# Gates of a gated attention block worked out per four batches, with ten slots for keys and queries and fewer operand copies

**Profiler page.** How to read it: one execution, slowest core, us unless ns; L and a number is a source line. 1 busy time by engine, 2 the same in 40 slices (tenths; PEclk the granted TensorE clock), 3 DMA queues, 4 the chain that set the end, 5 groups by cost and what they waited for, 6 DMA issues and landing times.

```text
span 470.0 us, 13531 instructions
## 1 busy us (share of the span) xinstructions
PE 368.0 (78%) x4268; PEld 267.1 (57%) x4268; DVE 379.1 (81%) x1169; ACT 310.6 (66%) x819; POOL 256.2 (55%) x264
## 2 busy tenths in 40 slices
PE   1657979887888889887988978898888888977711
PEld 1444757565666656665666656565656566655500
DVE  2531749999898969998899989798999989686983
ACT  4623748676867858685768778686877786564541
POOL 8042344748393636657393846466573939364432
PEclk9997989999998989998999999899999999898965
DMA  5934032333425241434325252503343241311121
GB/s 156 262 84 120 20 115 68 98 112 93 140 73 159 71 133 36 128 100 116 115 74 159 72 160 70 148 21 118 111 117 116 70 118 51 91 51 48 45 67 45
DMA packets 51085, 46.44 MB, mean 99 GB/s; under 512 B 12404, under 2 KB 46558, under 8 KB 51016
## 3 DMA queue, kind: packets, MB, share of 16 engines
q1 hardware_dynamic: 51016, 45.59, 33.2%
HBM read 27.80 MB, written 8.39 MB: 77 GB/s over the span
## 4 chain that ended last, share of the span: by engine, by line
SPq 31%; issue 29%; DVE 12%; PE 11%; DMA 9%; POOL 5%; ACT 1%; DVEq 0%; POOLq 0%
SPq L317 7%; SPq L319 6%; SPq L321 6%; PE qk_ps L1150 6%; DMA arg_rhs<-parts 5%; SPq L323 4%; SPq L278 4%; DVE neg_a L884 3%; PE arg_ps L1131 3%; DMA x_in<-x 3%; POOL parts L425 2%; DVE z_scale L996 2%; SPq L329 2%; DVE z_amax L990 1%; DVE lin L1022 1%
## 5 line engine op out<-in xcount | busy, mean ns | idle before, releaser
L1150 PE MATMUL qk_ps<-q_blk,kT 128*128 128x256 f32 (+1 forms) x512 | 110.5, 419 | 0.0
L469 POOL TENSOR_TENSOR y<-y,w_head 128x512 f32<-128x512 f32 x32 | 40.8, 1274 | 107.5 <-DVE y L981 107.5
L1150 PEld LDWEIGHTS qk_ps<-q_blk,kT 128*128 128x128 f32 (+1 forms) x512 | 70.1, 178 | 17.5 <-issue 4.0
L551 ACT ACTIVATE d_sb<-arg_ps 128x512 f32<-128x512 f32 x96 | 56.8, 591 | 34.4 <-PE arg_ps L1131 34.2
L830 DVE TENSOR_TENSOR c_sb<-d_sb,qk_ps 128x512 f32<-128x512 f32 x96 | 64.3, 669 | 9.7 <-PE qk_ps L1150 9.3
L1131 PE MATMUL arg_ps<-arg_rhs,arg_lhs 117*128 117x512 bf16 x96 | 39.8, 415 | 30.8 <-DMA arg_rhs<-parts 30.8
L1176 PE MATMUL u_ps<-c_sb,v_row 64*32 64x64 f32 (+1 forms) x2048 | 49.3, 224 | 8.8 <-DVE c_sb L830 8.8
L425 POOL TENSOR_SCALAR parts<-a_m 16x512 bf16<-16x512 f32 x16 | 9.8, 610 | 81.7 <-issue 62.3
L1176 PEld LDWEIGHTS u_ps<-c_sb,v_row 64*32 64x32 f32 (+1 forms) x2048 | 34.3, 107 | 22.6 <-DVE c_sb L830 11.3
L393 POOL TENSOR_TENSOR res<-res,lin 128x512 f32<-128x512 f32 x32 | 40.9, 1279 | 9.1 <-DVE lin L1022 9.1
L477 POOL TENSOR_TENSOR res<-res,y 128x512 f32<-128x512 f32 x32 | 41.1, 1285 | 7.5 <-DMA res<-x 5.3
(11 more groups left out here) (117 smaller groups left out, 912.3 us busy)
## 6 DMA issues: line engine op xcount, KB each, us to landing
x_in<-x SPq DMA_DIRECT2D x32, 256.0 KB, 3.2
c_in<-ctx SPq DMA_DIRECT2D x32, 256.0 KB, 3.8
q_blk<-qT SPq DMA_DIRECT2D x128, 64.0 KB, 2.6
res<-x SPq DMA_DIRECT2D x32, 256.0 KB, 2.9
out<-res SPq DMA_DIRECT2D x32, 256.0 KB, 2.4
arg_rhs<-c_rhs SPq DMA_DIRECT2D x2, 702.0 KB
arg_lhs<-parts SPq DMA_DIRECT2D x48, 4.0 KB, 2.1
arg_lhs<-parts SPq DMA_DIRECT2D x48, 8.0 KB, 1.8
```

Of the source, the lines that this page charges most:

```text
L469: pool.tensor_tensor(y_rows, y_rows, w_head[:, :].unsqueeze(1).to_broadcast([P, T, E]), ALU.mult).then_inc(y_weighted, 1)
L551: act.activation(d_sb[:, i], arg_ps[:, :, :], ACT.Exp).then_inc(exp_done[i], 1)
L1150: return pe.matmul(bank[keys, heads], kT[:, b.n0 % SLOTS, n, t, keys], q_blk[:, b.n0 % SLOTS, :, c:c + HALF], start=True, stop=True)
```

**Starting point.**

| what | value |
|---|---|
| time, median of 3 runs | 469.46 us (467.78 to 474.79) |
| the profiled execution | 472.86 us, span 470.0 us, granted TensorE clock 0.945 |
| busy | PE 78%, DVE 81%, ACT 66%, POOL 55% of the span |
| chain of waits | SyncE's queue 31%, issue 29%, DVE 12%, PE 11%, DMA 9%, POOL 5% |
| its largest lines | SyncE L317 7%, L319 6%, L321 6%, L323 5%, L278 4% (DMA issues); `qk_ps` L1150 6%; landing of `arg_rhs` 5% |
| copies into `arg_lhs` | 48 of 4 KB and 48 of 8 KB, median 2.1 and 1.8 us from issue to landing |
| first exponent matmul | starts at 41.4 us |
| `q_dec`, `k_dec` on POOL, 100 to 400 us | 658 and 610 ns each, 24 of each |
| `weigh_heads`, `residual`, `output` on POOL | 1,274, 1,290 and 1,277 ns each |

**Task.**

```python
log_fg = log_sigmoid(fgate_preact)                 # gates: [q, k, v] @ kernel + bias, per head
cs = cumsum(log_fg)
log_D = where(causal, cs[i] - cs[j] + igate[j], -inf)
max_log_D = max(log_D, over j)
D = exp(log_D - max_log_D)
C = (q @ k.T / sqrt(DH)) * D
h = (C / (maximum(abs(sum(C)), exp(-max_log_D)) + 1e-6)) @ v
x = x + tanh(g_xattn) * head_layernorm(h)
# ffn: layernorm(x), per-row int8 rounding, int8 matmul with rhs, scales back
x = x + tanh(g_ffn) * ffn(layernorm(x))
```

**Modification.**

- Gates are worked out for four batches (a quad) at a time; the gate tiles are twice as large (32 rows of `parts` and `a_m`, 16 before), and the gate chain starts four to five steps ahead.
- `c_in`, `q_row`, `qT` and `kT` have ten slots (four before), `q_blk` three (four before). The prologue has ten steps (five before), and loads, transposes and query rows run nine to twelve steps ahead.
- The exponent operands take 6 copies for a pair of batches (12 before). They wait for all three parts at once, and SyncE issues them at the end of its step, behind the store and the load of the residual. `arg_rhs` has four quarters, and LOW takes two matmuls.
- On GpSimd `decayed_q` and `decayed_k` move from the end of the step, three batches ahead, to between `weigh_heads`, `residual` and `output`, two ahead.
- The gate banks of `misc` alternate, and the waits that guard them change with them.

```diff
-SLOTS = 4
-AHEAD, BEHIND = 5, 3
+SLOTS = 4
+LONG = 10
+BLOCKS = 3
+QUAD = 4
+AHEAD, BEHIND = 10, 3
...
-                sp.wait_ge(part_done[p], pair_of(b).count())
+                for p in range(PARTS):
+                    sp.wait_ge(part_done[p], quad_of(b).count())
                 wait(sp, arg_made[HIGH1], b + -3)
-                rows = slice(ROW_A + p * 2 * NH, ROW_A + (p + 1) * 2 * NH)
-                quarters = parts[:, p, 0:S].rearrange("n (c j) -> n c j", j=HALF)
-                sp.dma_start(arg_lhs[rows, slot, LOW].rearrange("n (c j) -> n c j", j=HALF), quarters[:, 0::3])\
-                  .then_inc(arg_loaded[p][slot], 16)
-                sp.dma_start(arg_lhs[rows, slot, HIGH0:].rearrange("n g j -> n (g j)"), parts[:, p, 0:S])\
-                  .then_inc(arg_loaded[p][slot], 16)
-                sp.dma_start(arg_rhs[ROW_M + p:ROW_M + p + 1, slot].rearrange("o n g i -> o n (g i)"),
-                             parts[:, p, S:S + GROUPS * HALF]).then_inc(arg_loaded[p][slot], 16)
-                sp.dma_start(arg_rhs[ROW_M_UPPER + p:ROW_M_UPPER + p + 1, slot, :, LOW],
-                             parts[:, p, S + GROUPS * HALF:]).then_inc(arg_loaded[p][slot], 16)
+                for p in range(PARTS):
+                    sp.dma_start(arg_rhs[ROW_M + p:ROW_M + p + 1, slot].rearrange("o n g i -> o n (g i)"),
+                                 parts[heads, p, S:]).then_inc(arg_loaded[slot], 16)
+                rows = slice(ROW_A, ROW_A + PARTS * 2 * NH)
+                for half, quarter in ((0, 0), (1, UPPER_LOW)):
+                    sp.dma_start(arg_lhs[rows, slot, LOW, HALF * half:HALF * (half + 1)],
+                                 parts[heads, :, HALF * quarter:HALF * (quarter + 1)])\
+                      .then_inc(arg_loaded[slot], 16)
+                sp.dma_start(arg_lhs[rows, slot, HIGH0:].rearrange("n g j -> n (g j)"), parts[heads, :, 0:S])\
+                  .then_inc(arg_loaded[slot], 16)
...
             def step(k):                                  # SyncE
-                load_x(k + 7)
-                exponent_operands(k + 1, 1)
-                exponent_operands(k + 1, 2)
-                load_ctx(k + 5)
-                q_blocks(k + 3)
-                exponent_operands(k + 2, 0)
+                load_x(k + 12)
+                load_ctx(k + 9)
+                q_blocks(k + 2)
                 store(k + -3)
                 load_residual(k)
+                exponent_operands(k + 1)
...
             def step(k):                                  # GpSimd
                 weigh_heads(k)
+                decayed_q(k + 2)
                 residual(k)
+                decayed_k(k + 2)
                 output(k + -2)
                 split_first(k + 3)
                 split_rest(k + 3)
                 split_second(k + 3)
                 values(k + 4)
-                decayed_q(k + 3)
-                decayed_k(k + 3)
                 split_third(k + 3)
...
                     parity, heads = pair_of(b).n % 2, slice(b.n % 2 * NH, (b.n % 2 + 1) * NH)
+                    if i == LOW:
+                        pe.matmul(arg_ps[0:HALF], arg_lhs[:, parity, LOW, 0:HALF], arg_rhs[:, parity, heads, LOW],
+                                  start=True, stop=True)
+                        last = pe.matmul(arg_ps[HALF:], arg_lhs[:, parity, LOW, HALF:],
+                                         arg_rhs[:, parity, heads, UPPER_LOW], start=True, stop=True)
...
             def step(k):                                  # TensorE
                 scores(k, HIGH1)
-                columns_k(k + 4)
-                columns_q(k + 4)
+                columns_k(k + 9)
+                columns_q(k + 9)
                 weighted_values(k)
-                cumulative(k + 2)
+                cumulative(k + 3)
                 make_state(k + 1)
-                a_rows(k + 2)
-                gate_products(k + 3)
+                a_rows(k + 3)
+                gate_products(k + 5)
                 basis_rows(k)
-                gate_rows(k + 3)
+                gate_rows(k + 5)
                 exponent(k + 1, LOW)
```

More of the change, by code:

```diff
@@ L25 @@
 LOW, HIGH0, HIGH1 = range(GROUPS)
-ROW_M, ROW_M_UPPER, ROW_A = 0, PARTS, 2 * PARTS
+QUARTERS = T * 2
+UPPER_LOW = 3
+ROW_M, ROW_A = 0, PARTS
 ROW_MASK = ROW_A + PARTS * 2 * NH
@@ L125, in flamingo_program @@
         lin = sb("lin", [P, T, E])
-        G = 2 * NH
+        G = QUAD * NH
         pre = sb("pre", [P, S])
[L129 to L138, removed]
+        gates = sb("gates", [P, T, QUAD, 2 * NH])
+        f_abs = sb("f_abs", [P, T, QUAD, NH])
+        f_exp = sb("f_exp", [P, T, QUAD, NH])
+        f_one = sb("f_one", [P, T, QUAD, NH])
+        f_log = sb("f_log", [P, T, QUAD, NH])
+        f_res = sb("f_res", [P, T, QUAD, NH])
+        f_min = sb("f_min", [P, T, QUAD, NH])
+        lf = sb("lf", [P, T, QUAD, NH])
+        cs = sb("cs", [P, T, QUAD, NH])
+        neg_a = sb("neg_a", [P, T, QUAD, NH])
         a_m = sb("a_m", [G, 2 * S])
@@ L205, in flamingo_program, with __init__, quad_of, starts_quad @@
         class At:
-            def __init__(self, eng, turn, n0, rate, values):
-                self.eng, self.turn, self.n0, self.rate, self.values = eng, turn, n0, rate, values
+            def __init__(self, n, total):
+                self.n, self.total = n, total
             def __add__(self, d):
-                return At(self.eng, self.turn, self.n0 + d, self.rate, self.values)
+                return At(self.n + d, self.total)
             def exists(self):
[L214 to L222, removed]
+                return 0 <= self.n < self.total
             def count(self):
-                return self.scaled(self.rate, self.n0 + 1)
+                return self.n + 1
+        def quad_of(b):
+            return At(b.n // QUAD, B // QUAD)
         def pair_of(b):
-            return At(b.eng, b.turn, b.n0 // 2, SLOTS // 2, b.values)
+            return At(b.n // 2, B // 2)
+        def starts_quad(b):
+            return b.n % QUAD == 0 and b.exists()
         def starts_pair(b):
-            return b.n0 % 2 == 0 and b.exists()
+            return b.n % 2 == 0 and b.exists()
         def wait(eng, semaphore, at):
@@ L243, in wait_last, with run_steps @@
                     return wait(eng, semaphore, at)
[L245 to L254, removed]
         def wait_dma(eng, semaphores, at, copies=1):
             if at.exists():
-                eng.wait_ge(semaphores[at.n0 % len(semaphores)], dma_count(semaphores, at, copies))
-        def run_steps(eng, step, before={}):
+                n = len(semaphores)
+                eng.wait_ge(semaphores[at.n % n], 16 * copies * (at.n // n + 1))
+        def run_steps(step, before={}):
             for k in range(-AHEAD, B + BEHIND):
@@ L265, in run_steps @@
                     before[k]()
-                step(At(eng, None, k, SLOTS, {}))
+                step(At(k, B))
         def dram(rows, at):
-            n = at.n0 if at.turn is None else at.turn * SLOTS + at.n0
-            return rows[:, bass.ds(n, 1)].rearrange("p b t e -> p (b t) e")
+            return rows[:, at.n]
         block = stack.enter_context(nc.Block())
@@ L277, in load @@
             def load(rows, dst, sems, at):
-                sp.dma_start(dst[:, at.n0 % SLOTS], dram(rows, at)).then_inc(sems[at.n0 % SLOTS], 16)
-            zero = At(sp, None, 0, SLOTS, {})
+                slot = at.n % len(sems)
+                sp.dma_start(dst[:, slot], dram(rows, at)).then_inc(sems[slot], 16)
+            zero = At(0, B)
             load(x_rows, x_in, x_loaded, zero)
@@ L290, in _ @@
             sp.wait_ge(preset, 1)
-            for b in range(2):
+            for m in range(QUAD):
                 for n, bias in ((0, ig_bias), (NH, fg_bias)):
-                    sp.dma_start(gate_bias[64 * b + n:64 * b + n + NH, :], bias.rearrange("(h a) -> h a", a=1))\
+                    sp.dma_start(gate_bias[32 * m + n:32 * m + n + NH, :], bias.rearrange("(h a) -> h a", a=1))\
                       .then_inc(gate_in, 16)
@@ L304, in _, with exponent_operands @@
                 sp.dma_start(arg_rhs[:, parity], c_rhs.bitcast(BF16)).then_inc(arg_in, 16)
-            def exponent_operands(b, p):
+            def exponent_operands(b):
                 if not starts_pair(b):
                     return
-                slot = pair_of(b).n0 % 2
-                if b.turn is None and b.n0 == 0:
+                pair = pair_of(b)
+                slot, heads = pair.n % 2, slice(2 * NH * (pair.n % 2), 2 * NH * (pair.n % 2 + 1))
+                if b.n == 0:
                     sp.wait_ge(arg_in, 4 * 16)
-                sp.wait_ge(part_done[p], pair_of(b).count())
+                for p in range(PARTS):
+                    sp.wait_ge(part_done[p], quad_of(b).count())
@@ L328, in store @@
                     sp.wait_ge(out_done, b.count())
-                    sp.dma_start(dram(out_rows, b), res[:, b.n0 % SLOTS]).then_inc(stored[b.n0 % SLOTS], 16)
```

(179 more changed lines are left out.)

301 lines of the change are left out of this document (147 added, 154 removed).

**Effect.** The kernel now needs 20.9% more time.

The changed kernel takes 570.17 us (median of 4 runs, 568.29 to 572.36) against 471.81 us for the kernel before in the same series: 1.209 times as long, 95% interval 1.197 to 1.222. The direction of the forecast held; 500 us, and the top of the range at 524 us, were far too low.

What follows compares the result with a forecast made beforehand. The prediction took the step-to-step chain, not a full engine, as the bound. Each pair waits 3.6 us more and saves 1.2 to 2: +30 us over 16 pairs, +2 us for start and end; likeliest 500 us, 8 in 10 between 474 and 524.

Steps and rivals of the forecast that it cites:

- The direction of the forecast: Whole kernel: slower at 0.75, within 2% at 0.13, faster by over 2% at 0.12.
- the start, put at +2 us: Prologue and end: more batches loaded before the first exponent, a lighter end; the two together guessed at +2 us.
- The copies behind the store: SyncE: operands there 12.1 us after `y`, about 8.5 us before the change; each pair waits some 3.6 us more.
- saved gate work: VectorE `neg_a` and scans: half the gate work goes, about 1.1 us a pair, some 1.6 with smaller gate operations.
- The decays on GpSimd: GpSimd: `decayed_q` and `decayed_k`, 0.66 and 0.61 us, come ahead of `output`, which ends about 5.1 us after `y`.
- their old 11.9 us: Steady part: time from one `y` to the next in a batch whose exponent operands are there in time.
- The strongest counter-case of the prediction: GpSimd, rid of half its splits, finishes `output` early; operands never late, batches about 11.7 us, about 440 us; faster: 0.12.

**Why the prediction was right in direction and far too small.**

**Main cause.** Two orders in the changed kernel put the work of the next batch behind the end of the last one. SyncE issues the six operand copies behind a store that waits for GpSimd's last residual addition, and GpSimd makes the decayed keys (`k_dec`), which TensorE needs in the middle of its step, between two residual operations that wait for the head result `y`. With the copies moved ahead of the store alone the kernel took 509.7 us, with the decays moved ahead of the residual work alone 538.0 us, with both 457.4 us, against 570.2 us as changed and 471.3 us before. Both moves thus take away the whole 99 us of loss and 14 us more, though the larger gate tiles and the longer prologue stay. The step of the prediction that failed is the wait for `k_dec`, which it put at nothing; the start, put at +2 us, is the second.

**The copies behind the store: right, and sized too low.** The prediction read from the order of SyncE's list that the operands would be there 12.1 us after `y`, where TensorE wants them at 5.1 us. In the trace after, `output` ended 4.96 us after `y` (5.1 foretold), and the exponent started 11.1 us after it, TensorE idle for 5.27 us before it. For a pair of batches the prediction counted 3.6 us of longer wait, less 1.2 to 2 us of saved gate work, and came to +30 us in all. With the decays moved ahead, so that only the operands are late, the steady part lost 46 us (31 batches of 14.13 instead of 12.64 us). What makes up the 16 us between was not separated; the granted clock was 0.89 to 0.91 there (100 to 400 us), against 0.97 to 0.99 before.

**The decays on GpSimd: the step that failed.** The prediction counted `decayed_q` and `decayed_k` only as 1.27 us that come before `output`. It did not ask who waits for them. TensorE multiplies `k_dec` with the values in the middle of its step, ahead of the basis matmul (`ub_ps`) that every head result runs through; before, `k_dec` was made a batch earlier and TensorE had no wait for it. In the trace after, the matmul of `k_dec` waits 46.6 us in 23 waits, and that in batches whose operands lie ready as well: 14 of these took 13.1 us on average, where the prediction kept their old 11.9 us. With the decays moved ahead they took 11.3 us. Moving the decays ahead took 32 us off the changed kernel (570.2 to 538.0 us), and 52 us off where the operands were no longer late (509.7 to 457.4 us).

**The two waits cover each other.** The steady part lost 79 us (31 batches of 15.19 instead of 12.64 us) against the +30 us foretold. TensorE waited 47.0 us for the operands, against 30.8 us in the kernel before: little more, since the wait for `k_dec` brings it to the exponent later. With the decays first, the wait for the operands rose to 66.9 us; with the operands first, the wait for `k_dec` stayed, at 48.4 us. Part of the loss is a lower clock as well: from 100 to 540 us TensorE's granted clock was 0.84 of full speed on average, against 0.97 before (70 to 440 us), and right after the idle 5.27 us the exponent's matmul took 0.64 us against 0.40 us in the batch before it. With both waits removed the clock was 0.98 from 100 to 430 us, so in these runs it followed the waiting; how many of the 79 us it carries was not separated.

**The start: guessed at +2 us, measured +21 us.** The prediction balanced a longer prologue against a lighter end. The end was not lighter (18.2 us from the last `y` in both kernels), and GpSimd took up the first `y` at 81.0 instead of 59.9 us. The first gate products stand behind the transposes of five batches in TensorE's list, and the fifth's `ctx`, queued behind the weights and operand constants, made TensorE wait 16.8 us. Loading batches 4 to 7 ahead of the constants brought the first `y` to 75.4 us and took about 8 us off the kernel; the wait then moved to `x` of batch 8. What makes up the other 15 us of the late start stays open.

**The gain that was there.** With both waits removed a batch takes 11.54 us against 12.64 us before, 34 us over 31 batches, and the late start takes 20 us back (first `y` at 79.5 us); the 14 us that are left are the difference to the kernel before (one run of the kernel with both moves). The strongest counter-case of the prediction, about 440 us when the operands are never late, was near in its price: 457.4 us, of which the late start is 20. It was wrong on the way there. GpSimd's lighter work did not bring `output` forward (4.96 us after `y`, 3.9 before); it took other orders on two engines.

**What to carry to other kernels.**

When work is made ready earlier, look at what stands in front of it in each engine's in-order list: a copy whose data lie ready still waits for the store ahead of it. The size of such a wait alone says little: SyncE stood at the store for 300 us in the changed kernel and still for 180 us in the kernel with both moves, where no operand copy stood behind it. The Trainium skill's page "DMA: Bandwidth & Descriptors" (Rules for kernel authors) says to issue a DMA early and to wait for it late; the trace agrees, since the same six copies ahead of the store took 60 us off the kernel. For each operation that moves in a list, ask both what it delays and who waits for it, and in a deeper prologue follow the loads that its first results need through the queue.

**What the runs showed of the hardware.**

VectorE's rounding `z_round` works on two halves of 128x256 f32. It took 0.60 us for both in the kernel before at 256.77 us, where GpSimd's operation ended at 256.80 us and the next began at 260.12:

```profile
255.54 1.26 POOL L393 TENSOR_TENSOR res<-res,lin 128x512 f32<-128x512 f32 x1
...
256.77 0.60 DVE L1010 TENSOR_SCALAR z_round<-z,z_inv 128x256 f32<-128x256 f32 x2
```

In the kernel after, where GpSimd's two-input operations ran beside it, the same took 1.71 and 2.39 us:

```profile
314.53 1.27 POOL L464 TENSOR_TENSOR res<-res,y 128x512 f32<-128x512 f32 x1
...
314.87 1.71 DVE L995 TENSOR_SCALAR z_round<-z,z_inv 128x256 f32<-128x256 f32 x2
...
315.76 0.67 POOL L404 TENSOR_TENSOR k_dec<-c_in,decay_col 128x256 f32<-128x256 f32 x1
...
328.12 2.39 DVE L995 TENSOR_SCALAR z_round<-z,z_inv 128x256 f32<-128x256 f32 x2
...
329.29 1.07 POOL L446 TENSOR_TENSOR v_row<-c_in 128x496 f32<-128x496 f32 x1
```

Each of these four halves ended 0.08 to 0.16 us after a GpSimd operation did: at 315.96 and 316.58 us (GpSimd at 315.80 and 316.43), and at 329.41 and 330.51 us (329.33 and 330.36). Over the run the mean of a half rose from 738 to 966 ns and the busy time from 44.7 to 59.3 us, for the same 64 halves: some of VectorE's busy time looks to be waiting for GpSimd. No run here took GpSimd's work away to prove it. It is not what the changed kernel lost, since with both moves, at 457.4 us, the mean was 1,063 ns. The Trainium skill's page "SBUF — State Buffer" (Who interferes with whom) says that VectorE and GpSimd share a pair of ports, which VectorE takes in its two-port modes (`tensor_scalar` can enter them): whoever issues first holds the pair for the whole instruction while the other is fully blocked. The trace fits that, with halves that end just behind GpSimd's operations; which mode `z_round` ran in is not shown. Moving work on GpSimd can also move such collisions.
